# A decoder layer on one core: seven constant loads move from the first batch to the prologue of attention, and slot 6 of that batch gets two more idle products

## The edit

The block that issues the seven constants moves from batch 0, slot 11, to the prologue, slot 12. In program order it now stands behind the load of batch 0's values (prologue, slot 10), the last issue of the prologue before. The count of idle products at batch 0, slot 6 goes from 1 to 3.

```diff
-                **{(0, sl): 1 for sl in range(7)}}
+                **{(0, sl): 3 if sl == 6 else 1 for sl in range(7)}}
...
-                if it == 0 and sl == 11:
+                if it == -1 and sl == 12:
                     sp.wait_ge(consts_set, 2)
                     for dst, src in ((wo[:], rows(Wo)), (rb1c[:], rb1), (rw1[:], rows(rW1)), (rw2[:, :, 0:E], rows(rW2)),
                                      (rb2r[:], rb2.partition_broadcast(P)), (upper[:], upper_in), (starts[:], tile_starts_in)):
```

## What the kernel has to compute

```python
x = x + state_space(layernorm(x), ...)                      # x: (8, 224, 512)
# cross-attention: ctx is (8, 750, 256), 16 heads of 32
q = heads(layernorm(x) @ Wq + bq); k = heads(ctx @ Wk + bk); v = heads(ctx @ Wv + bv)
x = x + concat(softmax(q @ k.T / sqrt(32)) @ v) @ Wo + bo
probs = softmax(gelu(x @ rW1 + rb1) @ rW2 + rb2)            # router, top 2 of 4
x = x + sum over the 2 chosen e of probs[e] * (gelu(x @ We1[e] + be1[e]) @ We2[e] + be2[e])
```

## Baseline

| | before |
|---|---|
| time, median of 3 runs | 2513.08 us |
| profiled execution, its own time | 2508.85 us |
| its span | 2507.2 us |
| mean granted clock of TensorE in it | 0.978 of full |
| busy share: PE / DVE / ACT / POOL | 95% / 58% / 49% / 56% |

### Profiler output for the unedited kernel

The page is one execution under the profiler, slowest core; times in us unless marked ns, Lnnn a source line. Parts: engine busy times, 40 slices in busy tenths (PEclk is TensorE's granted clock), DMA queues, the critical chain, the costliest instruction groups (busy, mean ns, idle before and its releaser), DMA issues. The chain is left out here.

```text
span 2507.2 us, 39657 instructions
## 1 busy us (share of the span) xinstructions
PE 2381.0 (95%) x14454; PEld 1996.8 (80%) x14454; DVE 1447.3 (58%) x1996; ACT 1232.8 (49%) x2671; POOL 1405.2 (56%) x1024
## 2 busy tenths in 40 slices
PE   6999899999999999879999899888999999999997
PEld 5867579999999996547766766665988999999997
DVE  7904599999999993546666766663432232112322
ACT  4335288888888872334454444542532333323332
POOL 2413389999999992456566556752170170007586
PEclk9999989999999999889999999889999999999999
DMA  4326777667776674455546554622440140002323
GB/s 115 124 73 205 245 225 219 187 204 214 215 221 190 197 219 133 125 141 123 120 123 143 126 131 114 177 67 68 170 164 18 41 156 28 23 17 101 109 77 108
DMA packets 233848, 341.94 MB, mean 136 GB/s; under 512 B 35199, under 2 KB 161799, under 8 KB 232661
## 3 DMA queue, kind: packets, MB, share of 16 engines
q1 hardware_dynamic: 214981, 286.22, 40.1%
q0 software_dynamic: 14624, 50.40, 6.2%
q10 hardware_dynamic: 4080, 3.18, 0.5%
HBM read 212.08 MB, written 127.65 MB: 136 GB/s over the span
## 5 line engine op out<-in xcount | busy, mean ns | idle before, releaser
L997 DVE TENSOR_TENSOR_SCAN s_h<-s_decay,s_ub 128x928 f32<-128x928 f32 x256 | 529.2, 2082 | 8.4 <-PE s_ub L1026 1.1
L917 ACT ACTIVATE s_decay<-s_dt,s_A 128x224 f32<-128x224 f32 x1024 | 388.0, 472 | 0.0
L2280 DVE TENSOR_TENSOR e_hl<-e_ps,e_hh 128x256 fp32r<-128x256 f32 x256 | 108.0, 424 | 484.5 <-ACT e_ps L2357 482.2
L1046 PE MATMUL s_yps<-s_hc,identity 128*128 128x224 f32 x1792 | 381.0, 353 | 0.0
L1397 DVE TENSOR_REDUCE t_nmax<-t_ps 112x1 fp32r<-112x752 f32 x256 | 240.1, 938 | 235.0 <-PE t_ps L1723 234.6
L2356 ACT ACTIVATE e_hh<-e_ps,e_b 128x256 fp32r<-128x256 f32 x256 | 121.5, 475 | 483.7 <-PE e_ps L2393 483.3
L1354 POOL TENSOR_TENSOR t_part<-t_pT 125x672 f32<-125x672 f32 x128 | 206.7, 1615 | 265.8 <-ACT t_pT L1628 263.2
L1046 PEld LDWEIGHTS s_yps<-s_hc,identity 128*128 128x128 f32 x1792 | 322.1, 190 | 0.4
L1628 ACT ACTIVATE t_pT<-t_ps 125x448 f32<-125x448 f32 x384 | 181.0, 545 | 256.0 <-PE t_ps L1749 254.0
L856 POOL TENSOR_TENSOR s_hc<-s_h,carry 128x896 f32<-128x896 f32 x128 | 246.9, 1950 | 26.1 <-DVE s_h L997 12.4
L856 POOL TENSOR_TENSOR s_hc<-s_h,s_Cc 128x896 f32<-128x896 f32 x128 | 246.1, 1946 | 21.1 <-PE s_yps L1044 12.1
(11 more groups left out here) (270 smaller groups left out, 5200.6 us busy)
## 6 DMA issues: line engine op xcount, KB each, us to landing
s_ut<-ut_d SPq DMA_DIRECT2D x192, 128.0 KB, 3.3
carry<-in_L_ffn_We POOLq DMA_DIRECT2D x24, 1024.0 KB, 5.9
t_k<-kh_d SPq DMA_DIRECT2D x64, 375.0 KB, 6.4
xs_d<-s_zero SPq DMA_DIRECT2D x30, 512.0 KB
ut_d<-a_x SPq DMA_DIRECT2D x31, 448.0 KB, 5.3
kh_d<-s_kh SPq DMA_DIRECT2D x32, 375.0 KB, 2.6
kl_d<-s_kl SPq DMA_DIRECT2D x32, 375.0 KB, 3.8
v_d<-s_v SPq DMA_DIRECT2D x48, 250.0 KB
```

Source lines behind the costliest of these rows:

```text
L917: ins = nc.scalar.activation(decay[:, u % 2, :, n, 2:SLOT], dts[:, u % 2].rearrange("p (s t) -> p s t", s=NSEG), ACT.Exp, scale=A[:, u % C ...
L997: nc.vector.tensor_tensor_scan(h[:, k].rearrange("p n t -> p (n t)"), decay[:, u % 2, k].rearrange("p n t -> p (n t)"), ub[:, s % 2, AT:AT ...
L1046: ins = nc.tensor.matmul(yps[:, u % 2, 0:L], ident[:], hc[:, u % 2, :, n], start=(n == 0), stop=False)
```

## Measured

About level: a run takes 0.4% less time than it did.

| | before | after |
|---|---|---|
| time, median of 22 runs each | 2515.15 us | 2504.18 us |
| lowest and highest | 2506.85 to 2528.31 | 2493.48 to 2510.04 |
| profiled execution, its own time | 2508.85 us | 2506.35 us |
| its span | 2507.2 us | 2504.7 us |

After against before is 0.996, 95% interval 0.995 to 0.997: 11 us less, 7.5 to 12.6 by the interval. The two profiled executions differ by 2.5 us only; why is told further down.

A forecast was written before the change was run, and what follows sets the result against it. The prediction took the matrix engine (PE), busy 95% of the span where the change acts, as the limit; 6.9 us gap plus 2 slow clock minus 1 idle products saves 8 us, giving 2505 us, range 2500 to 2511.

The forecast's parts named there:

- The gap: Before the second batch's first product: PE's 6.91 us idle is a wait for keys queued behind 3.1 MB of constants; removed.
- The slow clock behind the gap: Start of the second batch: PE runs slowly after the gap, one projection 3.42 us against 1.97; about 2 us saved.
- The sum: Whole kernel: 6.9 us of gap plus 2 of slow clock minus 1 for idle products, 8 us saved.
- The two idle products: Slot 6, first batch: 1.8 us added, about half hidden by the vector engine's work; possible clock gain in slot 7 counted nothing.
- The keys of slot 8 have some 15 us to land: First batch: constants moved behind the values take 18.3 us to issue, leaving slot 8's keys some 15 us to land.
- The way to a slower kernel that the prediction named: Slot 8: constants last beyond 1040 us, delay its keys, gap moves ahead, idle products cost 1.8 us; 2516 us; slower: 0.04.
- Nothing later takes it back: After the second batch's start: the 8 us saved lasts, since PE stays the limit to the end.

## Review

### Why the prediction was right, and which steps of it were not

The attention function works through batches of 16 slots, one head each; batches are counted from 0, so that batch 1 is the second. SyncE issues all loads on one queue, the keys for four slots at a time.

**The gap.** The prediction read 6.9 us of unexplained idle time of TensorE before the second batch as a wait for keys queued behind 3.1 MB of constants, and this is the main cause of the gain. In the kernel before, the last part of these keys landed 11.4 us after its issue, 0.04 us ahead of the first score; with the constants issued just behind the keys instead of ahead of them, it landed after 6.6 us, the gap was gone, and the kernel took 2504.49 us against 2513.54, though the constants still filled the DMA engines in that same time. The Trainium skill, DMA: Bandwidth & Descriptors, section "Queues, rings and completion order", says that on each DMA engine descriptors are consumed in ring order. These traces agree: the same keys took 11.4 us with the constants ahead of them in the queue and 6.6 with the constants behind. Of the lateness, the data ahead was the larger part. SyncE began to issue the keys at 1072.86, 2.96 us after the first score of slot 14 started, against 2.23 us after the change. It issued their last part 2.5 us later by the same measure (5.56 against 3.06), and that part took 4.9 us longer to land (11.4 against 6.5).

**The slow clock behind the gap.** The prediction put what TensorE loses at a low clock behind the gap at about 2 us. From the first score of the second batch to its second projection the kernel before takes 6.29 us and the one after 3.86, so it was 2.4. The granted clock shows it, in windows of the kernel before (us, then busy us and instructions of PE, PEld, DVE, ACT, POOL, then granted clock, DMA share, GB/s):

```profile
1085.00:1088.00 3.00, 1.10 (x4) 1.12 (x5) 0.12 (x1) 0.00 (x0) 0.00 (x0) 0.52 0.33 91
1088.00:1092.00 4.00, 4.00 (x11) 2.12 (x9) 0.82 (x1) 1.42 (x3) 2.08 (x2) 0.50 0.26 71
```

and of the kernel after:

```profile
1079.00:1082.00 3.00, 3.00 (x16) 1.90 (x15) 0.94 (x1) 1.42 (x3) 0.80 (x1) 1.00 0.18 54
1082.00:1085.00 3.00, 3.00 (x19) 1.53 (x18) 2.42 (x4) 0.53 (x1) 2.13 (x3) 1.00 0.25 74
```

At the same work TensorE was at 1.2 GHz before and is at 2.4 GHz after. It goes with the gap: in the two kernels that stood idle there, 6.9 and 8.2 us, the first projection of the batch took 3.42 and 2.75 us, and in the three without a gap 1.88. From slot 8 of the first batch to the second projection of the second the kernel after is 9.3 us quicker (44.56 against 53.82); with the constants moved and nothing else these take 44.52 us.

**The sum.** The prediction added up 6.9 us of gap and 2 of slow clock, took off 1 for the idle products, and so came from 2513.08 to 2505 us. Measured were 11 us less in the medians, 10 with the move alone. That 2504.18 lies so near is in part luck: the kernel before, 2513.08 us in the three runs that were known, is 2515.15 in 22, and the saving was 3 us larger than the sum. In the traces the gap and the clock make 9.3 us, and the idle products added nothing to the time that could be measured; the other 1.7 us lie within the interval of the result (7.5 to 12.6 us). With only the idle products added and the constants in their old place the gap was 8.2 us, so the 6.9 us of the one trace that was read is not a constant.

**The two idle products, put at a cost of 1 us and at no gain: both sizes were off.** With the products alone, the constants in their old place, the time did not move (ratio 1.0006, 0.9991 to 1.0021). In the traces they cost 0.6 us in slot 6: from its idle products to the first score of slot 7 are 5.75 us with three, in both kernels that have them, and 5.17 or 5.18 with one. They give as much back in slot 7, because they did keep the clock up for longer. The transposed scores of that slot (L1749) took 1.60 us in all three kernels with one product and 0.92 in both with three. Before and after:

```profile
1028.09 1.60 PE L1749 MATMUL t_ps<-t_q,t_k 98*125 98x224 f32 x6
...
1032.07 3.37 PE L1765 MATMUL t_ps<-t_pT,t_v 125*32 125x224 f32 x48
```

```profile
1025.48 0.92 PE L1749 MATMUL t_ps<-t_q,t_k 98*125 98x224 f32 x6
...
1029.41 4.71 PE L1765 MATMUL t_ps<-t_pT,t_v 125*32 125x224 f32 x48
```

From the first score of slot 7 to the products with the values (L1765) are 5.02 us before and 4.39 after. Then the kernel after loses 1.3 us in these products, 4.71 us against 3.37, as the granted clock is 0.50 from 1029.27 to 1033.27 us, nearly all of them. With the idle products alone they took 3.22, so the two products by themselves do not do that; why the clock rose later in the kernel after stays open.

**"The keys of slot 8 have some 15 us to land": this step failed.** The prediction held that the constants, moved ahead, would be through in time for the keys of slots 8 to 11 of the first batch. It took the 18 us that SyncE needed to issue them in the first batch for what it would need in the prologue. There they stand behind 1.5 MB of values, and SyncE was held 25.7 us. The keys of slot 8 were issued up to 1027.26 and the last part took 9.7 us: it landed at 1036.96, 1.1 us ahead of the first score of slot 8 at 1038.08. In the kernel before that margin was 7.5 us (1025.18 + 6.7 against 1039.37), and with the move alone it was 0.1 us (1027.92 + 9.7 against 1037.75). The way to a slower kernel that the prediction named, keys of slot 8 held up by the constants, was missed by little.

**"Nothing later takes it back": true of the medians, not of the profiled pair.** The prediction gave as the reason that TensorE stays the limit to the end. From the first projection of the attention function (at 966.39 and 963.55 us) to the second projection of batch 1, the second batch, the pair differs by 7.7 us (the 9.3 from slot 8 on, less mainly the 1.3 above), to the rank products of batch 2's slot 12 by 3.7, and to the end by nothing (1540.8 and 1541.2 us). The kernel after is 2.8 us ahead already at that first projection, where nothing was changed yet, so the 2.5 us between the spans say nothing of the change. Some 4 us of the 7.7 are lost in slot 13 of batch 1. VectorE in that slot in the kernel before (start us, duration us):

```profile
1162.73 0.34 DVE L1540 TENSOR_SCALAR t_oT<-t_rinv,t_bvc 128x224 f32<-128x224 f32 x1
```

and its GpSimd:

```profile
1162.83 2.61 POOL L1370 TENSOR_TENSOR t_xb<-carry,t_bor 112x512 f32<-112x512 f32 x2 [1.69 <-issue]
```

The same two, and TensorE behind them, in the kernel after:

```profile
1152.21 2.98 DVE L1540 TENSOR_SCALAR t_oT<-t_rinv,t_bvc 128x224 f32<-128x224 f32 x1
```

```profile
1150.99 2.51 POOL L1370 TENSOR_TENSOR t_xb<-carry,t_bor 112x512 f32<-112x512 f32 x2 [0.37 <-issue]
1153.45 1.61 POOL L1354 TENSOR_TENSOR t_part<-t_pT 125x672 f32<-125x672 f32 x1
```

```profile
1155.61 2.00 PE L1850 MATMUL t_ps<-t_xnT,t_rw 128*128 128x224 f32 x8 [2.20 <-DVE t_rh L1452]
```

VectorE's scaling takes 0.34 us where it starts just ahead of GpSimd's addition, and 2.98 us where it starts behind it: it ends at 1155.19, when GpSimd's next addition has ended as well. TensorE then waits 2.20 us and runs slowly for a while. Starting behind is not enough: in slot 13 of batch 2 the scaling started 0.8 and 0.9 us behind the same additions and took 0.60 us before and 0.55 after. The Trainium skill, SBUF — State Buffer, section "SBUF: two separate sides", says that VectorE and GpSimd share a port pair as an exclusive lock: of a GpSimd instruction and a VectorE one that uses the pair (in a 2-port mode, or with two SBUF inputs), whichever starts first has it for the whole instruction. The durations agree in part, as the 2.98 us outlasted the additions under way and the next one too; that the scaling uses this pair, no run here isolates.

The rest of the 7.7 us goes the same way: in slot 13 of batch 5 the scaling took 0.34 us before and 2.57 after, and across it the difference of the pair falls from 3.3 us to nothing. In batches 1 to 7 TensorE waited for VectorE behind such a long scaling once in the kernel before (2.9 us) and three times in the kernel after (6.8 us in all). It did so once with only the move to the prologue, once with the constants just behind the keys, and twice with the idle products alone. From the same first projection to the end these three need 1531.9, 1531.8 and 1545.1 us, against 1540.8 before: with one such wait each, the two kernels that free the keys are 9 us quicker than the kernel before, which fits the medians. That GpSimd starts earlier in one trace and later in another looks like chance, but each kernel was traced once, so that is not shown.

### What to carry to other kernels

A large load that nobody needs soon cost nothing measurable here by its own bytes, but by what was queued behind it: look for the first transfer behind it whose landing somebody waits for, and issue the large one after that transfer, or far enough ahead. An idle gap that the profile gives to no engine ("issue") can be settled by adding a transfer's issue time and its time to landing: here the sum met the end of the gap within 0.04 us, and within 0.12 in a second trace. When a block of loads is moved ahead in a queue, add up the data that already stands there, and recheck the margin of the next transfer that somebody waits for; here it shrank from 7.5 us to 1.1, and to 0.1 with the move alone.

### What the runs showed of the hardware

Issuing can block: SyncE needed 25.7 us for seven issues behind the values in the prologue, some 18 us in slot 11 of the first batch and 12.2 us in its slot 15 (1075.49 to 1087.72). The first of the seven, the same 1 MB each time, took 6.66, 0.59 and 0.46 us. So the queue also delays the engine that feeds it. And one VectorE scaling of 0.34 us took up to 3.65 us with GpSimd's additions beside it; which of them are hit differs between the traces, and two that differed in the profiled pair were worth 4.1 and 3.4 us, each over a quarter of the 11 us that this change gained.
